# Gate bias and limit moved from VectorE to ScalarE in a ViT tower with a mixture of experts

### What is the reference?

```python
h = tok(x, W, b, pos_emb)
h = h + attn(layernorm(h), w_in, w_out, gamma, beta)
x = layernorm(h)                                   # 1024 x 256
combine = softmax of the top 4 router logits       # 1024 x 8
gate_up = einsum('nd,ejd->nej', x, gate_up_proj) + gate_up_proj_bias
gate, up = split(gate_up, 2)
gate = minimum(gate, 7.0)
up = clip(up, -7.0, 7.0)
act = (up + 1.0) * gate * sigmoid(1.702 * gate)
out = einsum('nei,edi->ned', act, down_proj) + down_proj_bias
h = h + einsum('ned,ne->nd', out, combine)
```

### What was edited?

"g" is taken out of VectorE's list and put into ScalarE's, directly ahead of each "sil". ScalarE writes max(LIMIT - gate, 0), with a scale of -1 and a bias of LIMIT minus the gate's bias, and "sil" takes the activation with a scale of -ALPHA and a bias of ALPHA * LIMIT. GpSimd prepares the bias in two instructions instead of one, and waits once more before it overwrites it. What else stands in the lists keeps its order. The diff, with the lists cut:

```diff
--- before.py
+++ after.py
@@ vector_order (the opening, cut) @@
...
-        ("norm2", 4), ("g", 0), ("den", 5), ("lgT", 0), ("u", 0), ("compare", 0), ("g", 1), ("m", 0), ("mix", 5),
-        ("u", 1), ("g", 2), ("x2T", 4), ("proj", 5), ("m", 1), ("norm2", 5), ("den", 6), ("u", 2), ("m", 2), ("g", 3),
...
-        ("proj", 7), ("norm2", 7), ("g", 6), ("m", 5), ("take", (0, 2)), ("u", 6), ("g", 7), ("x2T", 6), ("x2T", 7),
-        ("m", 6), ("u", 7), ("g", 8), ("m", 7), ("u", 8), ("take", (0, 3)), ("g", 9), ("m", 8), ("lgT", 1), ("u", 9),
...
+        ("norm2", 4), ("den", 5), ("lgT", 0), ("u", 0), ("compare", 0), ("m", 0), ("mix", 5),
+        ("u", 1), ("x2T", 4), ("proj", 5), ("m", 1), ("norm2", 5), ("den", 6), ("u", 2), ("m", 2), 
...
+        ("proj", 7), ("norm2", 7), ("m", 5), ("take", (0, 2)), ("u", 6), ("x2T", 6), ("x2T", 7),
+        ("m", 6), ("u", 7), ("m", 7), ("u", 8), ("take", (0, 3)), ("m", 8), ("lgT", 1), ("u", 9),
...
-        rest += (unit("take", p // IC - 1) if p % IC == LAG else []) + [("g", p), ("m", p - 1), ("u", p)]
+        rest += (unit("take", p // IC - 1) if p % IC == LAG else []) + [("m", p - 1), ("u", p)]
@@ scalar_order: every ("g", p) now stands right before ("sil", p) (cut) @@
...
-        ("x2T", 2), ("x2T", 3), ("scores", 5), ("logits", 0), ("sil", 0), ("split", (1, 2)), ("rT", 5), ("ah", 0),
-        ("sil", 1), ("x2T", 4), ("split", (1, 3)), ("router", 0), ("scores", 6), ("ah", 1), ("sil", 2), ("rT", 6),
...
-        ("ah", 5), ("sil", 6), ("x2T", 6), ("x2T", 7), ("ah", 6), ("cTf", 0), ("sil", 7), ("ah", 7), ("split", (1, 4)),
...
+        ("x2T", 2), ("x2T", 3), ("scores", 5), ("logits", 0), ("g", 0), ("sil", 0), ("split", (1, 2)), ("rT", 5), ("ah", 0),
+        ("g", 1), ("sil", 1), ("x2T", 4), ("split", (1, 3)), ("router", 0), ("scores", 6), ("ah", 1), ("g", 2), ("sil", 2), ("rT", 6),
...
+        ("ah", 5), ("g", 6), ("sil", 6), ("x2T", 6), ("x2T", 7), ("ah", 6), ("cTf", 0), ("g", 7), ("sil", 7), ("ah", 7), ("split", (1, 4)),
...
-        rest += [("sil", p), ("ah", p - 1)] + split_after(p)
+        rest += [("g", p), ("sil", p), ("ah", p - 1)] + split_after(p)
@@ build @@
         offset = sb("offset", [P, 2 * IC])
+        top = sb("top", [P, 1])
         lg = sb("lg", [P, NT, EXPERTS])
         lmax = sb("lmax", [P, NT])
         ex = sb("ex", [P, NT, EXPERTS])
@@ -709,11 +710,19 @@
                 elif kind == "cTf":
                     arrived(act_eng, job)
                     nc.scalar.copy(cTf[at][:], bank(job)[0:3 * 32, :]).then_inc(freed(job), 1)
+                elif kind == "g":
+                    e, _ = unit_of(at)
+                    act_eng.wait_ge(bias_ready, e + 1)
+                    if at >= 2:
+                        act_eng.wait_ge(swish_done, at - 1)
+                    act_eng.wait_ge(gu_ready, at * 2 + 1)
+                    nc.scalar.activation(gate[:, at % 2], gate_ps[buffer_of(at)], ACT.Relu, scale=-1.0,
+                                         bias=bias[e % 2][:, at % IC:at % IC + 1]).then_inc(gate_done, 1)
                 elif kind == "sil":
                     act_eng.wait_ge(gate_done, at + 1)
                     if at >= 2:
                         act_eng.wait_ge(m_done, at - 1)
-                    nc.scalar.activation(swish[:, at % 2], gate[:, at % 2], ACT.Silu, scale=ALPHA)\
+                    nc.scalar.activation(swish[:, at % 2], gate[:, at % 2], ACT.Silu, scale=-ALPHA, bias=top[:])\
                         .then_inc(swish_done, 1)
                 elif kind == "ah":
                     act_eng.wait_ge(m_done, at + 1)
@@ -741,7 +750,8 @@
             nc.gpsimd.memset(power[:], -0.5)
             nc.gpsimd.memset(zeros[:], 0.0).then_inc(zeroed, 1)
             nc.gpsimd.memset(comb_r[:].bitcast(F32), 0.0)
-            nc.gpsimd.memset(offset[:, 0:IC], 0.0)
+            nc.gpsimd.memset(offset[:, 0:IC], LIMIT)
+            nc.gpsimd.memset(top[:], ALPHA * LIMIT)
             link(nc.gpsimd.memset(offset[:, IC:2 * IC], 1.0))
             for kind, at in gp_order:
                 if kind == "tok":
@@ -775,8 +785,11 @@
                     if k == 0:
                         if e > 1:
                             pool.wait_ge(up_done, last_step(e - 2) + 1)
-                        nc.gpsimd.tensor_tensor(bias[e % 2][:], raw[raw_of(e)][:, 0:BIASES], offset[:], ALU.add)\
-                            .then_inc(bias_ready, 1)
+                            pool.wait_ge(gate_done, last_step(e - 2) + 1)
+
+                        nc.gpsimd.tensor_tensor(bias[e % 2][:, 0:IC], offset[:, 0:IC], raw[raw_of(e)][:, 0:IC], ALU.subtract)
+                        nc.gpsimd.tensor_tensor(bias[e % 2][:, IC:2 * IC], raw[raw_of(e)][:, IC:2 * IC], offset[:, IC:2 * IC],
+                                                ALU.add).then_inc(bias_ready, 1)
                     cols = slice(k * PIECE, (k + 1) * PIECE)
                     nc.gpsimd.tensor_tensor(wlo[e % 2][:, cols], source_of(e, k), whi[e % 2][:, cols].bitcast(F32),
                                             ALU.subtract).then_inc(wlo_ready, 1)
@@ -950,14 +963,9 @@
                     nc.vector.scalar_tensor_tensor(out=h[:, t], in0=y_of(u, i), scalar=ex[:, t, e:e + 1],
                                                    in1=h[:, t], op0=ALU.mult, op1=ALU.add).then_inc(y_added, 1)
                     done[0] += 1
-                elif kind == "g":
+                elif kind == "u":
                     e, _ = unit_of(at)
                     dve.wait_ge(bias_ready, e + 1)
-                    dve.wait_ge(gu_ready, at * 2 + 1)
-                    nc.vector.tensor_scalar(gate[:, at % 2], gate_ps[buffer_of(at)], bias[e % 2][:, at % IC:at % IC + 1],
-                                            LIMIT, ALU.add, ALU.min).then_inc(gate_done, 1)
-                elif kind == "u":
-                    e, _ = unit_of(at)
                     dve.wait_ge(gu_ready, at * 2 + 2)
                     nc.vector.tensor_scalar(up[:, at % 2], up_ps[buffer_of(at)],
                                             bias[e % 2][:, IC + at % IC:IC + at % IC + 1], LIMIT + 1, ALU.add,
```

More of the change, by code:

```diff
@@ L97, in vector_order @@
         ("proj", 3), ("den", 4), ("norm2", 3), ("mix", 4), ("x2T", 1), ("rw", 0), ("x2T", 2), ("x2T", 3), ("proj", 4),
[8 rows of a table removed]
+        ("norm2", 4), ("den", 5), ("lgT", 0), ("u", 0), ("compare", 0), ("m", 0), ("mix", 5),
+        ("u", 1), ("x2T", 4), ("proj", 5), ("m", 1), ("norm2", 5), ("den", 6), ("u", 2), ("m", 2),
+        ("mix", 6), ("rank", 0), ("u", 3), ("x2T", 5), ("m", 3), ("proj", 6), ("pick", 0), ("u", 4),
+        ("den", 7), ("take", (0, 0)), ("m", 4), ("norm2", 6), ("mix", 7), ("take", (0, 1)), ("u", 5),
[4 rows of a table added]
         ("take", (1, 3)), ("downb", 0), ("m", 12), ("downb", 1), ("take", (2, 0)), ("u", 13), ("take", (2, 1)),
-        ("g", 14), ("take", (2, 2)), ("m", 13), ("take", (2, 3)), ("u", 14), ("m", 14), ("g", 15), ("u", 15),
-        ("downb", 2), ("downb", 3), ("m", 15), ("g", 16), ("u", 16), ("m", 16),
+        ("take", (2, 2)), ("m", 13), ("take", (2, 3)), ("u", 14), ("m", 14), ("u", 15),
+        ("downb", 2), ("downb", 3), ("m", 15), ("u", 16), ("m", 16),
     ]
@@ L135, in scalar_order @@
         ("rT", 3), ("split", (1, 0)), ("x2T", 0), ("v", 7), ("scores", 4), ("x2T", 1), ("rT", 4), ("split", (1, 1)),
[1 row of a table removed]
-        ("sil", 1), ("x2T", 4), ("split", (1, 3)), ("router", 0), ("scores", 6), ("ah", 1), ("sil", 2), ("rT", 6),
-        ("sil", 3), ("ah", 2), ("x2T", 5), ("ah", 3), ("sil", 4), ("scores", 7), ("rT", 7), ("sil", 5), ("ah", 4),
-        ("ah", 5), ("sil", 6), ("x2T", 6), ("x2T", 7), ("ah", 6), ("cTf", 0), ("sil", 7), ("ah", 7), ("split", (1, 4)),
[L140 to L143, removed]
[5 rows of a table added]
+        ("ah", 10), ("split", (2, 0)), ("ah", 11), ("router", 1), ("split", (2, 1)), ("g", 12), ("sil", 12), ("split", (2, 2)),
+        ("g", 13), ("sil", 13), ("split", (2, 3)), ("ah", 12), ("cTf", 1), ("g", 14), ("sil", 14), ("ah", 13), ("g", 15), ("sil", 15), ("ah", 14),
+        ("split", (2, 4)), ("split", (2, 5)), ("g", 16), ("sil", 16), ("ah", 15), ("ah", 16),
     ]
```

### What did one profiled run look like?

The page is one execution under the profiler, slowest core; times in us unless marked ns, Lnnn a source line. Parts: engine busy times, 40 slices in busy tenths (PEclk is TensorE's granted clock), DMA queues, the critical chain, the costliest instruction groups (busy, mean ns, idle before and its releaser), DMA issues.

```text
span 387.4 us, 8414 instructions
## 1 busy us (share of the span) xinstructions
PE 359.8 (93%) x3388; PEld 305.7 (79%) x3388; DVE 253.4 (65%) x486; ACT 148.7 (38%) x262; POOL 209.9 (54%) x196
## 2 busy tenths in 40 slices
PE   5979868679979999999999999999999999999996
PEld 3858755456757878898888888888888888888886
DVE  0459459998999895686755475474556556465564
ACT  1114255423664351634344244334334334333221
POOL 1547816978674263829556356546626644652321
PEclk9989999986999999999999999999999999999999
DMA  6920203003101006013022112103210000000012
GB/s 199 350 85 27 83 33 83 4 3 86 55 18 41 2 2 217 3 55 89 21 67 72 29 33 76 56 2 82 54 30 0 3 0 1 2 0 3 0 41 70
DMA packets 11383, 20.07 MB, mean 52 GB/s; under 512 B 1392, under 2 KB 3664, under 8 KB 11344
## 3 DMA queue, kind: packets, MB, share of 16 engines
q1 hardware_dynamic: 11344, 19.52, 16.8%
HBM read 18.47 MB, written 1.05 MB: 50 GB/s over the span
## 4 chain that ended last, share of the span: by engine, by line
PE 74%; DVE 12%; POOL 6%; issue 5%; ACT 1%; DMA 1%; SPq 0%; DVEq 0%; ACTq 0%; POOLq 0%
PE bank L432 9%; PE bank L433 8%; PE bank L434 8%; PE scores L432 6%; PE scores L433 6%; PE scores L434 6%; PE bank L465 5%; PE bank L467 5%; PE bank L466 5%; PE bank L513 5%; PE scores L466 3%; PE scores L465 3%; PE scores L467 3%; POOL wlo L781 2%; DVE h L885 1%
## 5 line engine op out<-in xcount | busy, mean ns | idle before, releaser
L791 POOL TENSOR_TENSOR halves<-first,halves 128x512 fp32r<-128x512 f32 x63 | 83.2, 1324 | 114.7 <-ACT halves L722 99.7
L716 ACT ACTIVATE first<-first 128x512 f32<-128x512 f32 x64 | 40.4, 632 | 133.9 <-DVE first L957 133.9
L432 PE MATMUL bank<-xh,whi 128*128 128x512 f32 x160 | 64.0, 400 | 2.3 <-DVE first L957 1.6
L781 POOL TENSOR_TENSOR wlo<-raw,whi 128x512 fp32r<-128x512 f32 x48 | 63.1, 1323 | 1.8 <-ACT whi L701 1.8
L957 DVE TENSOR_SCALAR first<-bank,bias 128x512 f32<-128x512 f32 x40 | 30.0, 749 | 51.2 <-PE bank L434 51.1
L433 PE MATMUL bank<-xl,whi 128*128 128x512 f32 x160 | 62.7, 392 | 0.0
L434 PE MATMUL bank<-xh,wlo 128*128 128x512 f32 x160 | 62.4, 390 | 0.0
L722 ACT CAST halves<-first 128x512 fp32r<-128x512 f32 x64 | 39.5, 619 | 24.8 <-DVE first L970 13.0
L970 DVE SCALAR_TENSOR_TENSOR first<-first 128x512 f32<-128x512 f32 x64 | 47.0, 734 | 1.0 <-issue 0.4
L465 PE MATMUL bank<-whi,halves 128*128 128x256 f32 x152 | 43.2, 284 | 0.6 <-POOL halves L791 0.6
L467 PE MATMUL bank<-whi,halves 128*128 128x256 f32 x152 | 43.0, 283 | 0.0
(11 more groups left out here) (142 smaller groups left out, 727.2 us busy)
## 6 DMA issues: line engine op xcount, KB each, us to landing
raw<-in_wffn SPq DMA_DIRECT2D x40, 256.0 KB, 2.7
raw<-in_x SPq DMA_DIRECT2D x7, 384.0 KB, 6.2
raw<-in_wffn SPq DMA_DIRECT2D x8, 260.0 KB, 2.7
out<-h SPq DMA_DIRECT2D x8, 128.0 KB, 2.0
second<-in_wtok SPq DMA_DIRECT2D x3, 256.0 KB, 4.5
raw<-in_wqkv SPq DMA_DIRECT2D x1, 768.0 KB, 8.2
raw<-in_x SPq DMA_DIRECT2D x3, 128.0 KB, 2.6
wo<-in_wo SPq DMA_DIRECT2D x1, 256.0 KB, 6.3
```

Source lines behind the costliest of these rows:

```text
L432: nc.tensor.matmul(dst, wh, xhi, start=first, stop=False)
L716: nc.scalar.activation(swish[:, at % 2], gate[:, at % 2], ACT.Silu, scale=ALPHA)\
L781: nc.gpsimd.tensor_tensor(wlo[e % 2][:, cols], source_of(e, k), whi[e % 2][:, cols].bitcast(F32), ALU.subtract).then_inc(wlo_ready, 1)
L791: nc.gpsimd.tensor_tensor(al[:, at % 4], act[:, at % 2], ah[:, at % 4].bitcast(F32), ALU.subtract).then_inc(al_ready, 1)
```

### What were the times without the change?

| what | value |
|---|---|
| median of 3 runs | 387.47 us |
| profiled execution | 389.17 us, span 387.4 us |
| PE busy | 359.8 us (93%) |
| PE weight load busy | 305.7 us (79%) |
| DVE (VectorE) busy | 253.4 us (65%) |
| ACT (ScalarE) busy | 148.7 us (38%) |
| POOL (GpSimd) busy | 209.9 us (54%) |
| "g", line 957, from a ring bank | x40, 749 ns each |
| "g", line 957, from a score bank | x24, 751 ns each |

### What happened to the run time?

The kernel now needs 1.7% more time.

The changed kernel takes 393.95 us (median of 4 runs, 393.69 to 394.11) against 387.38 us for the kernel before beside it: a ratio of 1.0173, with a 95% interval of 1.0143 to 1.0203. It is 6.6 us slower. The prediction was 390.3 us, with 386.6 to 393.8 us as its range: the direction was right, and the loss was more than twice the 3 us forecast.

A forecast was written before the change was run, and what follows sets the result against it. The prediction took TensorE to bound the regular loop, from about 150 us on, and the woven part to decide: -0.5 + 2.5 + 1 = +3 us, giving 390.3 us, with a range of 386.6 to 393.8 us.

The forecast's parts named there:

- The regular loop hides the change: Regular loop: TensorE stays the bound from about 150 us; a 0.63 us gate fits ScalarE's 2.44 us idle; nothing gained or lost.
- The single buffer and the list's order make gates late: Woven part: "g" frees the single gate buffer but now stands behind "ah", which waits for "m", so "ga" and TensorE wait.
- The relief of VectorE would leave a gain of 0.5 us by the last attention tiles: g0 to g3, 98 to 115 us: VectorE gives up to 3 us, late gates eat nearly all, leaving 0.5 us gain.
- Gate 7 would be 2.5 us late: Woven part: "g" 7 follows "ah" 6 and "cTf" 0, ends near 142.4 us, so "ga" 8 starts some 2.5 us late.
- The sum: Woven part: early gates, gate 7, and gates 8 and 12 added as -0.5 + 2.5 + 1 = +3 us.
- The weight splits ahead of gate 8 and the router ahead of gate 12 would cost 1 us together: Woven part: "g" 8 behind two weight splits and "g" 12 behind the router's exponential, put at 1 us more together.
- Waits can be priced one by one: Woven part: assumption that separate gate delays add up, used in -0.5 + 2.5 + 1 = +3 us.
- The strongest way to the other side: Woven part: VectorE's first-gate time comes through whole (-3 us), late gates find TensorE other work; about 385 us; faster 0.12.

### Why the direction was right and the size was not

The main cause of the measured outcome: as long as attention and routing are woven in (steps 0 to 16), the gate's result sits in one PSUM buffer, and TensorE cannot begin the next gate product until the gate job has read it. The change put this job into ScalarE's list directly ahead of the activation of its step, behind a copy that waits for VectorE's product, behind weight splits, the router's exponential and table loads. TensorE then waited 9.4 us for it, against 1.6 us before, and the kernel went from 387.4 to 393.95 us. With the same jobs on the same engines and only the early gates moved forward in ScalarE's list, the kernel took 385.5 us against 387.0 us for the kernel before beside it. With the first 17 gates alone on ScalarE at the places of the change, it took 393.6 us; with the gates of the regular loop alone there, 386.5 us, which is no difference from 387.0 us. The first of these two had the product "m" on VectorE at its old length (749 ns on the mean) and lost all the same; the second had it at 1360 ns and lost nothing.

Point by point:

- **The regular loop hides the change.** Right. TensorE is busy in all of the 40 us from 300 us on, before and after, and the changed kernel is 4.07 us behind the kernel before at step 15 and 4.06 us behind at step 63, by the start of the job for the up half. The allowance for the gate in ScalarE's idle time was a little small: the gate takes 0.69 us and not 0.63, and the activation went from 0.63 to 0.72 us, since its bias is now an operand of 128 values. That operand adds 723 - 632 = 91 ns. The Trainium skill, on the page "ScalarE: Activation LUTs", section "What ACT_TABLE_LOAD costs", gives about 93 ns for such an operand; the trace agrees.
- **The single buffer and the list's order make gates late.** Right, and it is the mechanism of the loss. That the single buffer is needed for it is read from the waits; no run gave these steps a second buffer.
- **The relief of VectorE would leave a gain of 0.5 us by the last attention tiles.** Missed in the changed kernel, small either way. In the profiled executions it had lost 0.9 us between steps 0 and 6, with TensorE waiting 2.45 us for gate 2 and the granted clock at 0.50 of full speed between 110 and 112 us. The kernel with the same first 17 gates on ScalarE and the full clock there had won 0.2 us.
- **Gate 7 would be 2.5 us late.** Right in size: TensorE waited 2.07 us for it, and the kernel fell back by 2.5 us between steps 7 and 8. The sum had named 1.3 us of idle time to absorb some of this and had taken none off. It did not have gate 6 in front of it, for which TensorE waited 0.91 us; between steps 6 and 7 the kernel fell back by 0.6 us.
- **The weight splits ahead of gate 8 and the router ahead of gate 12 would cost 1 us together.** This is the step that failed. TensorE waited 0.75 us for gate 8, 1.79 us for gate 12, and 0.45 us for gate 14, which I had not looked at. The kernel fell back by 1.0 us between steps 8 and 9 and by 3.0 us between steps 12 and 15: some 4 us where the sum had 1. The trace of before had the material, a table load of 1.28 us each way around the router's exponential in ScalarE's timeline; the first of the two now stands ahead of gate 12:

```profile
161.55 1.28 ACT L708 ACT_TABLE_LOAD   x1
...
163.60 1.28 ACT L716 ACT_TABLE_LOAD   x1
```

- **Waits can be priced one by one.** I used this in the sum and again afterwards, and it is wrong for a list worked off in order. With the gates of the three longest waits (2, 7 and 12; 6.3 us together) moved forward, the kernel still took 393.3 us: the waits came up again at gates 8 (2.27 us) and 13 (2.17 us), which stood behind the same work. With 8 and 13 moved as well it took 387.7 us, and with all gates early but these two 390.55 us. A wait is not a loss of its own length either: with the first 17 gates alone on ScalarE TensorE waited 2.45 us for gate 2, and the kernel was only 0.1 us behind the kernel before at step 4, counted from step 0.

The strongest way to the other side was said to be 385 us, with VectorE's relief coming through whole. With all early gates moved forward the kernel took 385.5 us, but not for that reason: TensorE had no wait for a gate left, and from step 0 to step 63 its profiled execution took 277.4 us against 277.3 us before. The relief, priced at up to 3 us, bought nothing there. Where the 1.5 us of the medians come from stays open; the runs of the kernel before beside it spread from 385.7 to 390.0 us.

By stretches the profiled execution lost 0.9 us up to step 6, 0.6 us to step 7, 2.5 us to step 8 and 1.0 us to step 9, won 0.5 us by step 12, and lost 3.0 us to step 15: 7.5 us, where the medians differ by 6.6 us; that rest is not explained. How much of the 6.6 us falls to each single gate stays open, since the prices do not add up; nor was gate 14 or gate 6 moved alone.

### What carries over to other kernels?

When a job moves to an engine with an in-order list, ask for each instance what stands in front of it there, and when that is released, and compare this with when the job's reader needs the buffer back; the duration of the job says little. Place such a buffer release where its input is ready, ahead of copies, splits and table loads that nobody waits for as much. After one instance has been moved, read the waits again before the next is priced: behind the same work the next instance waits in its place.

### What did the runs show of the hardware?

Taking a job from VectorE made another of its jobs longer. The product "m" (line 970 before, 978 after the change), which reads two tensors from SBUF, took 0.68 us in the loop before and takes 1.74 us now. The loop's timelines of VectorE, before and after, and of GpSimd after:

```profile
302.24 0.68 DVE L970 SCALAR_TENSOR_TENSOR first<-first 128x512 f32<-128x512 f32 x1
```

```profile
303.53 1.74 DVE L978 SCALAR_TENSOR_TENSOR first<-first 128x512 f32<-128x512 f32 x1
```

```profile
303.43 1.30 POOL L804 TENSOR_TENSOR halves<-first,halves 128x512 fp32r<-128x512 f32 x1 [1.18 <-ACT halves L731]
304.68 1.74 POOL L794 TENSOR_TENSOR wlo<-raw,whi 128x512 fp32r<-128x512 f32 x1
```

VectorE now comes to "m" 0.1 us after GpSimd has begun its subtraction, and "m" ends 0.54 us after that subtraction has ended; the next GpSimd instruction is longer in turn, 1.74 us instead of 1.30. So the two took turns rather than ran together. The Trainium skill has this on the page "SBUF — State Buffer", section "SBUF: two separate sides": a VectorE instruction with two SBUF inputs and a GpSimd instruction that reads SBUF contend for one pair of ports, which one of them holds for its whole length. The trace agrees with this for an instruction of 1.30 us and one of 0.68 us. The longer product comes with the loop's gates: with these alone on ScalarE its mean was 1360 ns, and with the first 17 alone there 749 ns. VectorE saved 48 us of gates by this change and got 38.5 us of longer products (85.5 against 47.0 us); in a loop bound by TensorE neither moved the time.
